# Marking the chosen experts by value replacement, and gathering the first experts' rows straight from the index lists

## The edit

Three things change. First, the mask: `max` stays; then the two unused of the eight values found are overwritten by a number that stands only in two columns behind the 32 scores, `match_replace` writes a copy of the scores in which the values found are replaced by a very low number, and one comparison of that copy with the scores gives the mask, directly in bf16. `max_index`, the cast of the indices, the six index comparisons, the five additions and the cast of the mask go; two later operations read the bf16 mask. The scores lie in rows of 34 in place of 32. Second, the gathers of the first four experts take their indices directly from the lists, with no copy to a small tile, and third, these gathers wait for three of the five steps of the list in place of all five. GpSimd's first operation is now a small memset in place of an iota.

```diff
--- before.py
+++ after.py
@@ -2095,7 +2095,6 @@
     first.close()
 
 
-    ioe = sb("d_expert_no", [P, NE], F32)
     ios = sb("d_slot_no", [P, CAP], BF16)
     iof = sb("d_slot_no_f", [P, CAP], F32)
     tri = sb("d_earlier", [P, P], BF16)
@@ -2103,10 +2102,9 @@
     dump = sb("d_dump_row", [P, 2], F32)
     tmp = [sb(f"d_tmp{k}", [P, NB, NE], F32) for k in range(3)]
     sc = sb("d_scores", [P, NB, NE], F32)
-    val = sb("d_select", [P, NB, NE], F32)
+    val = sb("d_select", [P, NB, NE + 8 - TOPK], F32)
+    left = sb("d_select_left", [P, NB, NE + 8 - TOPK], F32)
     top = sb("d_top", [P, NB, 8], F32)
-    topi = sb("d_top_idx", [P, NB, 8], U32)
-    topf = sb("d_top_idx_f", [P, NB, 8], F32)
     mask = sb("d_mask", [P, NB, NE], F32)
     maskb = sb("d_mask_b", [P, NB, NE], BF16)
     pos = sb("d_pos", [P, NB, NE], F32)
@@ -2155,7 +2153,8 @@
 
 
     SOFTPLUS = 11
-    MASKED = SOFTPLUS + 4 + 2 * TOPK
+    MASKED = SOFTPLUS + 5
+    TAKEN, UNUSED = -3.0e38, -3.2e38
     LISTED = MASKED + 11
 
     LSTEPS = 5
@@ -2178,7 +2177,7 @@
 
         @block.gpsimd
         def _(pool):
-            pool.iota(ioe[:], [[1, NE]], base=0, channel_multiplier=0, allow_small_or_imprecise_dtypes=True).then_inc(s_k, 1)
+            pool.memset(val[:, :, NE:], UNUSED).then_inc(s_k, 1)
             pool.iota(iof[:], [[1, CAP]], base=0, channel_multiplier=0, allow_small_or_imprecise_dtypes=True).then_inc(s_k, 1)
             pool.iota(dump[:], [[S0, 2]], base=NB * P, channel_multiplier=1, allow_small_or_imprecise_dtypes=True).then_inc(s_k, 1)
             pool.memset(oneb[:], 1.0).then_inc(s_k, 1)
@@ -2205,23 +2204,28 @@
 
             def gather(e, buf, q):
 
-                pool.wait_ge(s_lst, 5 * q + 5)
-                if not isinstance(e, int) or e >= 4:
+                here = isinstance(e, int) and e < 4
+                pool.wait_ge(s_lst, 5 * q + (3 if here else 5))
+                if here:
+                    at, at_pair = gidx[:, e:e + 1], gpair[:, e // 2:e // 2 + 1]
+                else:
+                    at, at_pair = gst[:, buf, 0:1], gsp[:, buf // 2, 0:1]
                     pool.wait_ge(s_xt, e - 3)
-                pool.tensor_copy(gst[:, buf, :], gidx[:, bass.ds(e, 1)]).then_inc(s_gi, 1)
-                if buf % 2 == 0:
-                    pair = 2 * q + buf // 2
-                    pool.tensor_copy(gsp[:, buf // 2, :], gpair[:, bass.ds(pair, 1)]).then_inc(s_gpi, 1)
-                pool.wait_ge(s_gi, e + 1)
+                    pool.tensor_copy(gst[:, buf, :], gidx[:, bass.ds(e, 1)]).then_inc(s_gi, 1)
+                    if buf % 2 == 0:
+                        pair = 2 * q + buf // 2
+                        pool.tensor_copy(gsp[:, buf // 2, :], gpair[:, bass.ds(pair, 1)]).then_inc(s_gpi, 1)
+                    pool.wait_ge(s_gi, e - 3)
                 pool.wait_ge(s_hw, 16 * NG)
                 pool.nop(nofuse=True)
                 pool.indirect_dma_start(xg[:, buf, :], None, h_dram,
-                                        bass.IndirectOffsetOnAxis(ap=gst[:, buf, 0:1], axis=0)).then_inc(s_gt[buf], 16)
+                                        bass.IndirectOffsetOnAxis(ap=at, axis=0)).then_inc(s_gt[buf], 16)
                 if buf % 2 == 0:
-                    pool.wait_ge(s_gpi, pair + 1)
+                    if not here:
+                        pool.wait_ge(s_gpi, pair - 1)
                     pool.nop(nofuse=True)
                     pool.indirect_dma_start(xgp[:, buf // 2, :], None, h_dram,
-                                            bass.IndirectOffsetOnAxis(ap=gsp[:, buf // 2, 0:1], axis=0)).then_inc(s_gp[buf // 2], 16)
+                                            bass.IndirectOffsetOnAxis(ap=at_pair, axis=0)).then_inc(s_gp[buf // 2], 16)
 
             def scatter(e, par, start):
                 pool.tensor_copy(sst[:, par, :], sidx[:, bass.ds(e, 1), :].rearrange("p o a -> p (o a)")).then_inc(s_sci, 1)
@@ -2578,42 +2582,36 @@
             a, b_, c_ = tmp
             chain(dve.scalar_tensor_tensor(out=a[:], in0=lg[:], scalar=-1.0, in1=lg[:], op0=ALU.mult, op1=ALU.max))
             dve.wait_ge(s_act, 1)
-            e_ = b_
+            e_, em = b_, val[:, :, 0:NE]
             chain(dve.tensor_scalar(a[:], e_[:], 1.0, None, ALU.add))
-            chain(dve.tensor_scalar(val[:], a[:], -1.0, None, ALU.add))
-            chain(dve.tensor_scalar(pos[:], val[:], 0.0, None, ALU.is_equal))
-            chain(dve.tensor_scalar(val[:], val[:], 2.0 ** -24, None, ALU.max))
-            chain(dve.reciprocal(mask[:], val[:]))
+            chain(dve.tensor_scalar(em[:], a[:], -1.0, None, ALU.add))
+            chain(dve.tensor_scalar(pos[:], em[:], 0.0, None, ALU.is_equal))
+            chain(dve.tensor_scalar(em[:], em[:], 2.0 ** -24, None, ALU.max))
+            chain(dve.reciprocal(mask[:], em[:]))
             dve.wait_ge(s_act, 2)
             chain(dve.tensor_tensor(c_[:], c_[:], mask[:], ALU.mult))
-            chain(dve.scalar_tensor_tensor(out=c_[:], in0=val[:], scalar=2.0 ** -24, in1=c_[:], op0=ALU.is_gt, op1=ALU.mult))
+            chain(dve.scalar_tensor_tensor(out=c_[:], in0=em[:], scalar=2.0 ** -24, in1=c_[:], op0=ALU.is_gt, op1=ALU.mult))
             chain(dve.tensor_tensor(c_[:], c_[:], pos[:], ALU.add))
             chain(dve.tensor_tensor(e_[:], c_[:], e_[:], ALU.mult))
             chain(dve.scalar_tensor_tensor(out=c_[:], in0=lg[:], scalar=0.0, in1=e_[:], op0=ALU.max, op1=ALU.add))
             assert n[0] == SOFTPLUS
             dve.wait_ge(s_act, 3)
-            chain(dve.tensor_tensor(val[:], sc[:], bias[:].rearrange("p (o e) -> p o e", o=1).broadcast_to((P, NB, NE)), ALU.add))
+            chain(dve.tensor_tensor(em[:], sc[:], bias[:].rearrange("p (o e) -> p o e", o=1).broadcast_to((P, NB, NE)), ALU.add))
 
             for b in range(NB):
-                op = dve.max(top[:, b, :], val[:, b, :])
+                op = dve.max(top[:, b, :], val[:, b, 0:NE])
             chain(op)
+            chain(dve.memset(top[:, :, TOPK:8], UNUSED))
+            dve.wait_ge(s_k, 7)
             for b in range(NB):
-                op = dve.max_index(topi[:, b, :], top[:, b, :], val[:, b, :])
+                op = dve.match_replace(left[:, b, :], top[:, b, :], val[:, b, :], TAKEN)
             chain(op)
-            chain(dve.tensor_copy(topf[:], topi[:]))
             gated(0)
-            dve.wait_ge(s_k, 7)
-            iob = ioe[:].rearrange("p (o e) -> p o e", o=1).broadcast_to((P, NB, NE))
-            for k in range(TOPK):
-                dst = mask if k == 0 else a
-                chain(dve.tensor_tensor(dst[:], iob, topf[:, :, k:k + 1].broadcast_to((P, NB, NE)), ALU.is_equal))
-                if k:
-                    chain(dve.tensor_tensor(mask[:], mask[:], a[:], ALU.add))
-            chain(dve.tensor_copy(maskb[:], mask[:]))
+            chain(dve.tensor_tensor(maskb[:], left[:, :, 0:NE], em[:], ALU.not_equal))
             assert n[0] == MASKED, n[0]
             gated(1)
 
-            chain(dve.tensor_tensor(sc[:], sc[:], mask[:], ALU.mult))
+            chain(dve.tensor_tensor(sc[:], sc[:], maskb[:], ALU.mult))
             add(0)
             chain(dve.tensor_reduce(den[:], sc[:], AX.X, ALU.add))
             chain(dve.reciprocal(den[:], den[:]))
@@ -2627,7 +2625,7 @@
             chain(dve.tensor_copy(vals[:, :, :, 3], sc[:]))
             chain(dve.tensor_tensor(vals[:, :, :, 4], sc[:], vals[:, :, :, 3], ALU.subtract))
 
-            chain(dve.tensor_scalar(a[:], mask[:], -4096.0, 4096.0, ALU.mult, ALU.add))
+            chain(dve.tensor_scalar(a[:], maskb[:], -4096.0, 4096.0, ALU.mult, ALU.add))
             assert n[0] == LISTED - 1, n[0]
             dve.wait_ge(s_pos, 1)
             chain(dve.tensor_tensor(pos[:].rearrange("p b e -> p (b e)"), a[:].rearrange("p b e -> p (b e)"), LB[:], ALU.add))
```

## The program it belongs to

```python
# layer 1, mixture of experts: E = 32 experts, K = 6, H = 512, I = 256, CAP = 192, SCALE = 1.5
h = x.reshape(-1, Hd)                                  # 2048 tokens, layer-normed
logits = h @ gate_w.T
scores = jnp.sqrt(jax.nn.softplus(logits))
_, topk_idx = jax.lax.top_k(scores + bias[None, :], K)
topk_w = jnp.take_along_axis(scores, topk_idx, axis=1)
topk_w = topk_w / jnp.sum(topk_w, axis=-1, keepdims=True) * SCALE
...
pos = jnp.cumsum(onehot, axis=0) - 1                   # place in the expert's list
valid = pos < CAP
...
inter = jax.nn.silu(g) * u                             # per expert, on its gathered rows
yb = jnp.einsum('ech,ehi->eci', inter, w_down)
...
shared = clip(silu(h @ sg.T) * (h @ su.T), -10, 10) @ sd.T
return routed + shared
```

## The kernel as it stood

| quantity | before |
|---|---|
| median of 3 runs | 1519.26 us (1518.5 to 1519.91) |
| profiled execution | 1519.99 us |
| its span | 1518.2 us |
| PE (TensorE) busy | 1362.3 us, 90% |
| DVE (VectorE) busy | 1018.9 us, 67% |
| ACT (ScalarE) busy | 788.9 us, 52% |
| POOL (GpSimd) busy | 232.2 us, 15% |
| mean granted TensorE clock | 0.971 |

### Its profile

The page is one execution under the profiler, slowest core; times in us unless marked ns, Lnnn a source line. Parts: engine busy times, 40 slices in busy tenths (PEclk is TensorE's granted clock), DMA queues, the critical chain, the costliest instruction groups (busy, mean ns, idle before and its releaser), DMA issues. The chain is left out here.

```text
span 1518.2 us, 28674 instructions
## 1 busy us (share of the span) xinstructions
PE 1362.3 (90%) x8666; PEld 821.1 (54%) x8666; DVE 1018.9 (67%) x3254; ACT 788.9 (52%) x1796; POOL 232.2 (15%) x264
## 2 busy tenths in 40 slices
PE   3679999999998899999889999998598999999995
PEld 1335555555554544444355555554343777777772
DVE  8889999999985545646536777776588645555101
ACT  5767888878877533232157666666420233333320
POOL 3100000000000000000021000000011255555543
PEclk9899999999999999999989999999899999999998
DMA  8534343434320300000010000000422588888973
GB/s 258 146 83 95 91 118 78 121 87 112 98 72 9 125 0 0 0 0 1 0 43 15 15 15 14 14 1 2 164 109 100 172 249 248 250 251 253 267 186 49
DMA packets 62613, 148.50 MB, mean 98 GB/s; under 512 B 10728, under 2 KB 27766, under 8 KB 58316
## 3 DMA queue, kind: packets, MB, share of 16 engines
q1 hardware_dynamic: 48684, 113.61, 24.6%
q0 software_dynamic: 13856, 33.98, 9.9%
HBM read 112.16 MB, written 35.39 MB: 97 GB/s over the span
## 5 line engine op out<-in xcount | busy, mean ns | idle before, releaser
L774 DVE CUSTOM_DVE_ANT_0 masked_scores<-ps_max,band_mask 128x192 bf16<-128x192 f32 (+1 forms) x512 | 177.3, 384 | 20.5 <-PE ps_max L503 13.8
L383 ACT ACTIVATE probs_t<-ps_sc 128x448 f32<-128x448 f32 x256 | 138.9, 543 | 80.4 <-PE ps_sc L523 77.4
L1209 PE MATMUL f_ps<-f_xt,w_t 128*128 (+1 forms) x704 | 158.5, 379 | 4.8 <-DVE f_xt L1154 2.4
L377 ACT ACTIVATE nf_above<-nf_scaled,nf_sign_at 128x512 f16<-128x512 bf16 x231 | 161.5, 715 | 0.0
L2672 DVE TENSOR_TENSOR d_inter<-d_silu_g,d_su 128x384 f32<-128x384 f32 x32 | 17.7, 554 | 159.1 <-PE d_su L2377 153.9
L1792 ACT ACTIVATE c_probs<-c_s,c_negmax 128x128 f32<-128x128 f32 x256 | 90.6, 366 | 59.2 <-DVE c_negmax L1877 58.4
L1209 PEld LDWEIGHTS f_ps<-f_xt,w_t 128*128 128x128 bf16 x704 | 68.8, 98 | 87.4 <-issue 4.4
L503 PE MATMUL ps_max<-k_stack,q_stack 96*128 96x192 bf16 (+1 forms) x512 | 96.5, 272 | 20.0 <-DVE row_max L774 13.8
L2236 POOL DMA_INDIRECT out<-d_h,d_scatter_now x64 | 97.0, 1516 | 105.0 <-DMA out<-d_h,d_scatter_now 88.5
L2546 DVE TENSOR_SCALAR d_onehot<-d_slot_no,d_pos 128x192 bf16<-128x192 bf16 x512 | 101.8, 290 | 0.3 <-PE d_lb L2300 0.3
L503 PEld LDWEIGHTS ps_max<-k_stack,q_stack 96*128 96x128 bf16 x512 | 46.2, 101 | 92.3 <-issue 47.0
(11 more groups left out here) (338 smaller groups left out, 2760.4 us busy)
## 6 DMA issues: line engine op xcount, KB each, us to landing
d_wgu<-in_ex_gu SPq DMA_DIRECT2D x32, 1024.0 KB, 5.5
d_wdown<-in_ex_d SPq DMA_DIRECT2D x32, 512.0 KB, 5.7
dr_parts<-qk_parts SPq DMA_DIRECT2D x32, 384.0 KB, 4.7
q_stack<-dr_parts SPq DMA_DIRECT2D x32, 192.0 KB, 2.8
k_stack<-dr_parts SPq DMA_DIRECT2D x32, 192.0 KB, 3.4
out<-x_sb SPq DMA_DIRECT2D x17, 256.0 KB, 2.7
nf_w<-in_nf_w POOLq DMA_DIRECT2D x3, 1408.0 KB, 10.0
q_stack<-dr_parts SPq DMA_DIRECT2D x32, 128.0 KB, 2.4
```

Of the source, the lines that this page charges most:

```text
L377: act.activation(above[:, g, k, :], lvl[:, g, :], ACT.Sign, bias=cut[:, k - NDV:k - NDV + 1]).then_inc(s_sg, 1)
L383: act.activation(pt[:, c, :], SP[c % 2][:].rearrange("p a w -> p (a w)")[:, a:z], ACT.Exp, scale=D0 ** -0.5).then_inc(s_e, 1)
L774: op = dve.tensor_tensor_reduce(masked[:, c % 2, k, off:off + hi - lo], M[c % 2][:, k, off:off + hi - lo], mask[:, k, off:off + hi - lo], ...
L1209: mm = pe.matmul(bank[:], w12[:, m, kt, ft * P:(ft + 1) * P], xt[:, q, kt, bass.ds(g * N, N)], start=(kt == 0 and q == 0), stop=(kt == KT ...
```

## On the chip

About level: a run takes 0.49% less time than it did.

| | before | after |
|---|---|---|
| median of 14 runs each | 1519.17 us | 1511.99 us (1508.76 to 1516.51) |
| ratio | | 0.9951, 95% interval 0.9939 to 0.9963 |
| profiled execution, its span | 1519.99 us, 1518.2 us | 1509.6 us, 1507.9 us |

The kernel became faster by 7.2 us by the medians, and by 5.6 to 9.3 us by the interval. (In the reference as cut above, the down projection should read `'eci,ehi->ech'`.)

A forecast was written before the change was run, and what follows sets the result against it. TensorE was taken to set the last block's time, with two waits touched: mask 0.8, earlier gather issue 1.6, fewer stores met 0.5 and clock 1.7 us sum to 4.6 us, giving 1514.8 us, range 1512.8 to 1517.2 us.

The forecast's parts named there:

- a fixed train: Behind TensorE's two waits in the last block: matmuls with next to no gaps, so what is won there stays won.
- its 4.6 us: Forecast sum for the last block: 0.8 + 1.6 + 0.5 + 1.7 us; without the clock term 2.9 us.
- The mask: After the shared up projection: of some 8 us only TensorE's 0.8 us wait is on the path; replacement costs about the search.
- The issue of the gather: First expert's gather: shorter list wait (1.1 us), no copies (0.3 us) and less behind them, issued 1.6 us earlier.
- The way of the rows: First expert's rows, issue to landing: perhaps 0.5 us more, since the transfer meets fewer output stores.
- The clock: First turn and gate matmuls: clock may never fall, a little more likely than not; 1.7 us counted of 2.4 us lost.
- The end: Behind the matmul train at the kernel's end: the forecast sum has no term for it.
- The way in which the kernel might have been slower: Replacement over three times the search, early gathers queued behind output stores, clock low longer: 1521 us; slower by over 0.2%: 0.03.

## Looking back

### Why the prediction was right in its way and wrong in its size

The forecast was 1514.8 us, range 1512.8 to 1517.2 us; measured were 1511.99 us. It had the direction and the two places in the last block right, TensorE's wait for the mask and its wait for the first expert's rows. The step that failed is the one that put the end of the kernel at nothing: it held that behind the first expert all is a fixed train, and the end became 2.1 to 2.5 us shorter. Within the block it put too much on the clock and too little on the transfer of the rows. That its 4.6 us come close to the 4.9 us by which the block became shorter in the first pair of profiles is luck, as these two errors cancel.

The main cause: the change brings the first turned rows to TensorE 4.0 us earlier in the last block (69.73 us after its start, before 73.69 us), and it takes 2.5 us off the end of the kernel (36.6 us from the last shared gate projection, before 39.1 us), together 6.5 us, inside the measured 5.6 to 9.3 us. What remains to the 7.2 us of the medians is the clock at the first expert and the scatter of the runs, which here can't be split. In a second execution of the changed kernel the clock was low at the start of the block, which cost 1.7 us, and these rows came 2.2 us earlier than before.

- **The mask: its wait of 0.8 us and no more.** It was forecast that of 8 us of VectorE's work only TensorE's wait of 0.8 us counts. Counting begins 0.9 us earlier in the block, and with the new mask alone the gather of the first expert's rows is issued 0.93 us earlier. VectorE idles for the rest, for 4.67 us in one piece. The eight-value replacement costs what the search did (2.7 us for the 16 blocks), as assumed. The new mask also has room now: it is ready 7.8 us ahead of its reader, where in the kernel before a delay of 2.3 us in VectorE's chain, brought about by 100 added GpSimd memsets, delayed the first gather by 2.36 us.
- **The issue of the gather: 1.6 us forecast, 1.33 us measured**, with the new gathers alone (no copies, and a wait for three of the five steps of the list). The third step of the list ends 1.08 us before the fifth; the issue comes 0.9 us behind it, where 0.6 us had been assumed.
- **The way of the rows: the term that was too small.** 0.5 us had been set down for meeting fewer output stores. The way from the issue of the gather to the moment when TensorE turns its rows fell from 7.78 to 6.08 us, 1.7 us, and repeated within 0.15 us in the three other executions with the new gathers. With the old gathers and the stores of five token blocks held back it was 4.90 us: before the change 2.9 us of it were a queue behind 256 KB stores. On this way the stores' DMA queue moved 0.52 to 0.53 MB in all four executions with the new gathers, and 0.95 to 1.16 MB in the three with the old ones and free stores. How much of the 1.7 us this is worth stays open: with the new mask and the old gathers the way was already 6.61 us, at 0.95 MB, for a reason that no run shows, and from there to the changed kernel it is only the 0.5 us that had been forecast.
- **The clock: the step that failed inside the block.** A wait of 3.5 us or less was thought short enough to keep TensorE's clock up, a little more likely than not, worth up to 2.4 us. TensorE waited only 2.5 to 2.7 us, was busy for 1.1 to 1.9 us with the turn, and waited 1.05 us again; the granted clock fell to its lower level of 1.2 GHz at the first expert all the same, in all four executions with the new gathers, for 3.4 us in one and 6.8 us in three. From the first turn to the second expert took 12.86, 14.23, 14.24 and 14.51 us in them, against 13.84 us before. The expected 1.7 us can't be counted on; the one profile of the change that shows 1.0 us was a favourable case.
- **The end: the term that was missing.** The forecast held the end of the kernel for fixed, 0 us. Before the change it took GpSimd 2.6 us, not 0.2 us, to go from its last branch to the drain that closes its program, while two packets of 8 KB with instructions were fetched; the new gathers need 33 fewer GpSimd instructions in the trace (25 of them address arithmetic), and the fetch no longer falls there. The end was 38.8 to 39.1 us in all four executions with a fetch in it and 36.6 to 36.95 us in all four without. The new mask alone, which leaves GpSimd's program as long as it was, kept the fetch; the new gathers alone removed it; 33 memsets added to the changed kernel, some 390 us ahead of the fetch, brought it back (39.06 us), ahead of the last four scatters and not behind the last branch as expected; and 100 memsets added to the old kernel removed it (36.85 us). The Trainium skill, Runtime: NRT & Kernel Launch, section "Instruction fetch mechanics", says that an engine's instructions are brought in by DMA in blocks of 256, one after the other, and that crossing a block is mostly hidden. These traces show the transfers by DMA, here in packets of 8 KB; the block of 256 is not to be read from them. At this place the crossing is not hidden, as the 2.1 to 2.5 us show. With this term the forecast would have come to about 7 us, inside the measured 5.6 to 9.3 us.

The way in which the kernel might have been slower, a replacement over three times as dear as the search and gathers queued behind the stores, happened in neither half.

### What to carry to other kernels

A long train of matmuls passes on exactly what arrives ahead of it: look for the last wait before it, and count what the transfer that ends this wait has to queue behind, since an earlier issue can also overtake other transfers. Look at the last microseconds too, for instruction fetches between an engine's last waits: the length of that engine's program decides whether one falls there, whatever the shortened code was for, and a single profile of either kernel can't tell this from the change's own gain. A clock that drops in a short wait is best left out of the sum unless several executions show it kept.

### What the runs showed of the hardware that was not expected

- A fetch of instructions that falls among GpSimd's last operations cost 1.8 to 2.5 us, by the ends of 38.8 to 39.1 and 36.6 to 36.95 us, and moved with instructions added some 390 us earlier.
- One hundred GpSimd memsets of a single column, 3.35 us in all, stretched one VectorE operation of 128 x 512 float32 values from 0.43 to 2.77 us; in the changed kernel with 33 memsets, done in 1.15 us, it took 0.51 us and the first gather was issued no later (63.64 us into the block).
- TensorE was idle for 2.5 us, busy for 1.1 us and idle for 1.05 us, and in this last wait the granted clock fell to 0.5 and stayed there for 3.4 us. In another execution of the same kernel it fell 0.5 us after work had resumed behind a wait of 2.6 us, and stayed low for 6.8 us.
